# A mixture-of-experts layer: when the expert output buffer may be written again

## What was changed

Before, ACT writes the `ye` of slot t-1 once the scatter of slot t-2 is stored. After, it does so once the scatter of slot t-3 is stored, which is the one that read the same half of the buffer. PE's and POOL's instructions, the buffers and the order of ACT's work stay as they are; POOL still waits for the scatter ahead.

```diff
                     if before:
                         act.wait_ge(y_done, t)
-                        if not (isinstance(t, int) and t < 2):
-                            act.wait_ge(y_stored, 16 * (t - 1))
+                        if not (isinstance(t, int) and t < 3):
+                            act.wait_ge(y_stored, 16 * (t - 2))
                         act.activation(ye[:, 1 - k], p_y[:], ACT.Copy, scale=slot_weight[:, bass.ds(t - 1, 1)]
                                        ).then_inc(y_out, 1)
```

## The program it belongs to

```python
xn = layernorm(x)
# 8 experts, hidden width 352; each token goes to its 2 best experts
topk_w, topk_idx = top_k(softmax(xn @ gate_w), 2)
g = silu(einsum('td,edh->teh', xn, w_gate)) * einsum('td,edh->teh', xn, w_up)
routed = einsum('teh,ehd,te->td', g, w_down, comb)     # comb: the two weights of a token
shared = silu(xn @ sw_gate) * (xn @ sw_up) @ sw_down
out = x + attention(xn) + routed + shared
```

## Baseline

| | before |
|---|---|
| median of 3 runs | 2209.08 us (2208.24 to 2209.49) |
| the profiled execution: time, span | 2204.69 us, 2202.9 us |
| mean granted clock of PE | 0.982 |
| PE busy in the span | 2122.8 us (96%) |
| ACT busy in the span | 1207.1 us (55%) |
| POOL busy in the span | 1214.3 us (55%) |
| first to last start of L1625 (`ye`) | 1641.5 to 2113.0 us, 71 times |
| L1550, scatter: from issue to landing | 4.6 / 5.1 / 6.9 us (least, median, most) |

### One profiled run, no edit

One profiled execution on the slowest core, in us unless ns is written; L12 is line 12 of the kernel. 1 busy time (PEld: TensorE's weight loads), 2 busy tenths in 40 slices (PEclk: granted clock), 3 DMA queues, 4 the chain that ended last, 5 costly groups with the idle time before them and its releaser, 6 DMA issues.

```text
span 2202.9 us, 35613 instructions
## 1 busy us (share of the span) xinstructions
PE 2122.8 (96%) x11772; PEld 1464.6 (66%) x11772; DVE 1474.3 (67%) x2788; ACT 1207.1 (55%) x2149; POOL 1214.3 (55%) x519
## 2 busy tenths in 40 slices
PE   6999999998899999999999999999989999999999
PEld 5787777776445455555545455454458999999977
DVE  5333333335786777767776677776459999999954
ACT  4222222222255465655655566566669999999941
POOL 3122111112277798997988899899844444444410
PEclk9999999999799999999999999999999999999999
DMA  7322332341500202011030011001047644444477
GB/s 231 120 96 91 101 110 82 120 126 51 111 20 21 59 21 54 20 40 40 21 73 21 20 40 40 11 6 45 13 154 194 149 82 79 76 77 80 76 241 237
DMA packets 106582, 178.79 MB, mean 81 GB/s; under 512 B 22592, under 2 KB 32832, under 8 KB 106080
## 3 DMA queue, kind: packets, MB, share of 16 engines
q1 hardware_dynamic: 83408, 130.61, 20.4%
q0 software_dynamic: 18448, 38.24, 9.6%
q10 hardware_dynamic: 4608, 8.39, 1.0%
HBM read 104.95 MB, written 71.70 MB: 80 GB/s over the span
## 4 chain that ended last, share of the span: by engine, by line
PE 61%; DVE 6%; POOL 3%; DMA 2%; SPq 1%; issue 1%; ACT 1%; ACTq 0%; DVEq 0%; POOLq 0%
PE p_sc L1374 12%; PE p_o L1398 11%; PE p_prep L1350 10%; PE p_yr L1701 6%; PE p_ur L1690 6%; PE p_gr L1690 6%; PE p_a L1785 4%; DVE chunk_max L1264 2%; PE p_prep L1424 2%; POOL prob_sum L1185 2%; SPq L1131 1%; PE p_prep L1415 1%; DVE masked_scores L1267 1%; DVE masked_scores L1274 1%; DMA y_scratch<-ye,slot_token_and_weight 1%
## 5 line engine op out<-in xcount | busy, mean ns | idle before, releaser
L1185 POOL TENSOR_TENSOR prob_sum<-prob_sum,probs 128x2048 f32<-128x2048 f32 (+1 forms) x172 | 782.5, 4549 | 164.1 <-ACT probs L1231 125.1
L1231 ACT ACTIVATE probs<-p_sc 128x512 f32<-128x512 f32 x960 | 521.9, 601 | 354.2 <-PE p_sc L1374 240.5
L1264 DVE TENSOR_REDUCE chunk_max<-p_prep 128x1 f32<-128x1024 f32 x256 | 303.0, 1216 | 79.8 <-PE p_prep L1350 79.4
L1267 DVE CUSTOM_DVE_ANT_0 masked_scores<-p_prep,masked_tail 128x640 f32<-128x640 f32 (+3 forms) x256 | 252.5, 1019 | 89.4 <-PE p_prep L1350 89.3
L1550 POOL DMA_INDIRECT y_scratch<-ye,slot_token_and_weight x71 | 129.8, 1828 | 250.8 <-ACT ye L1625 250.8
L1398 PE MATMUL p_o<-probs,v_all 128*32 128x512 f32 (+3 forms) x2304 | 266.8, 535 | 0.1
L1635 DVE TENSOR_TENSOR gu_lr<-weights,gu_hr 128x704 fp32r<-128x704 f32 x284 | 240.6, 888 | 6.8 <-ACT gu_hr L1580 4.4
L1374 PE MATMUL p_sc<-q_rest,k_early 98*128 98x512 f32 x524 | 213.0, 439 | 4.1 <-DMA q_rest<-max_T 4.1
L373 POOL TENSOR_TENSOR hT_l<-hf,hT_h 128x512 fp32r<-128x512 f32 x40 | 51.9, 1296 | 296.7 <-ACT hT_h L434 296.7
L1580 ACT ACTIVATE gu_hr<-weights 128x704 fp32r x284 | 208.8, 787 | 8.3 <-PE p_ur L1690 5.7
L1350 PE MATMUL p_prep<-k_early,q_rest 96*128 96x512 f32 (+2 forms) x608 | 189.1, 398 | 19.0 <-DVE chunk_max L1264 12.0
(11 more groups left out here) (220 smaller groups left out, 4143.7 us busy)
## 6 DMA issues: line engine op xcount, KB each, us to landing
q_rest<-q_columns_scratch SPq DMA_DIRECT2D x84, 256.0 KB, 4.5
q_columns_scratch<-qT_h SPq DMA_DIRECT2D x32, 256.0 KB, 2.0
q_columns_scratch<-qT_l SPq DMA_DIRECT2D x32, 256.0 KB, 2.1
xr<-in_L_attn_x SPq DMA_DIRECT2D x32, 256.0 KB, 2.9
xn_scratch<-xn SPq DMA_DIRECT2D x8, 1024.0 KB, 5.4
y_scratch<-y_sb SPq DMA_DIRECT2D x32, 256.0 KB, 2.0
attention_scratch<-o_sb SPq DMA_DIRECT2D x32, 256.0 KB, 5.0
y_in<-y_scratch SPq DMA_DIRECT2D x32, 256.0 KB, 4.1
```

The source lines that it names most:

```text
L1185: pool.tensor_tensor(total, total, probs_of(g)[:, t0:HG], ALU.add).then_inc(added, 1)
L1231: act.activation(probs_of(g)[:, qt], p_sc[:, n % SC_BANKS], ACT.Exp, scale=SCALE).then_inc(exp_done, 1)
L1264: dve.tensor_reduce(chunk_max[:, b % 2, at:at + 1], bank, AX.X, ALU.max).then_inc(x_read, 1)
L1267: dve.tensor_tensor_reduce(out=masked_scores[:, n % 2, 0:cols], in0=bank[:, 0:cols], in1=mask[:, 2 * QB - cols:2 * QB], scale=1.0, scalar= ...
```

## Timing with the edit

New time over old: 0.9971, so close to no change.

Seven executions of each kernel in turn gave 2202.16 us (2199.48 to 2205.95) with the change and 2209.08 us (2202.89 to 2211.85) without it. The ratio is 0.9971, with a 95% interval of 0.9958 to 0.9985: between 3.3 and 9.3 us faster. The forecast was 2205.4 us.

The account below looks back on a forecast made before the run. The prediction took PE to bound the expert stage nearly throughout, at 6.67 us a slot. Gains of 2.5 + 0.5 + 0.7 = 3.7 us gave 2205.4 us, with a range of 2203.3 to 2207.8 us.

Parts of the forecast that it names:

- seven ACT waits of 9.2 us together: Expert stage: the scatter wait ends last on ACT 7 times in 71 slots; 9.2 us is all the change can remove.
- the longest (4.64 us, before the very last output): Before the very last output: removing this wait gives the last scatter a head start and PE nothing.
- 2.5 us early: First slots: PE needs 35.9 us for five slots, 2.5 us over 5 × 6.67, all counted as gained.
- 0.5 us later: Later waits among the five left after the last two outputs: an estimated gain of 0.5 us.
- 0.7 us at the end: Before the last slot: the last but one output waits 0.69 us ahead of its hidden rows; 0.7 us come off.
- The doubt that the first slots might lose their time to the weights themselves: First slots: the gain is smaller if their time is lost to expert weights still arriving; no size or chance given.
- Nothing is added: Late scatters now wait in POOL, which has slack because it gathers rows several slots ahead; no added cost.
- The strongest way to a slower kernel: POOL, blocked in a scatter, issues gathers late and PE waits for rows: about 2214 us; slower was given 0.03.
- The two things that could push it over 0.2%: All five waits coming back, or PE keeping its clock before the last slot; faster by over 0.2% was given 0.35.
- the five waits in the loop: Waits other than those before the last two outputs, 3.9 us together, mostly in the first slots; all might come back.
- PE keeping its clock at the last slot: Before the last slot: a shorter gap might let PE keep its clock, pushing the gain over 0.2%; no size given.

Follow-up runs that it names:

- second profile of the changed kernel: The changed kernel timed again with no edit, against the kernel before: 2203.74 us against 2208.11 us, ratio 0.9986.
- the kernel before's second profile: The kernel before timed against itself with no edit: 2207.32 us in 12 executions, ratio 0.9995.

## Review

### Why the prediction was right in its mechanism and wrong in its number

**The main cause of the measured outcome.** ACT no longer waits for the last scatter before it writes an output, so it is on time with the hidden rows and weights that PE needs next. That takes 4.2 us out of the expert stage: from the first to the last output's down product 469.9 and 468.8 us in two profiles of the kernel before, 465.7 us in both of the changed one. With the looser wait only in the loop, the loop's whole share came back (460.05 us to the last but one output, against 462.4 to 464.5 us with the old wait) and the end's did not; with it only at the last two outputs, the end's 0.8 us came back and the loop's did not.

**Where PE was bound, and which waits counted: right.** The prediction had PE at 6.67 us a slot nearly throughout, counted seven ACT waits of 9.2 us together, and left the longest (4.64 us, before the very last output) out of the sum. From the last output on the two kernels do take the same, 95.5 and 95.9 us before and 95.3 and 95.8 us with the change. And with the change all slots up to the last but one run at 460.03 / 69 = 6.67 us.

**The terms: 2.5 us early, 0.5 us later, 0.7 us at the end, 3.7 us in all; a little small.** The terms were the time that PE lost in the first slots, an estimate for the later waits in the loop, and the wait before the last slot. The early and later terms together measured 3.4 us on average instead of 3.0, and the end 0.8 us. In the trace that the forecast was read from, PE took 463.46 us from the first to the last but one output, against 460.04 us with the looser wait: 3.4 us lost. The early 2.5 us were right (those five slots take 33.35 us with the change and took 35.9 us), so the later term is the one set too small, 0.9 us instead of 0.5. That the loop's loss is not the same from run to run was missed: in the three profiles with the old wait in the loop PE lost 2.3, 3.4 and 4.5 us, where ACT's waits in the loop add up to 2.4, 3.8 and 4.4 us. All these waits fall before 1740 us, while weights are still being loaded (the last load is issued at 1732 us or before); in the kernel before the scatters took 4.7 to 6.9 us from 1640 to 1745 us, and 4.6 to 5.7 us from 1750 to 2085 us. That the loads make them late is likely but was not tested. I read one trace and took its loss for a constant. The doubt that the first slots might lose their time to the weights themselves did not hold: with the looser wait in the loop and the weights arriving as before, nothing was lost.

**"Nothing is added": right.** The forecast let POOL take over the wait at no cost. POOL did (14.4 us, 3 times, two of them in the last two scatters), and no wait of PE for gathered rows came of it. The strongest way to a slower kernel, gathers issued late behind a blocked scatter, for about 2214 us, did not occur: PE's only listed wait in the stage is the 3.1 us before the last slot. That POOL waits for the scatter ahead at all is what the Trainium skill asks for in "DMA: Bandwidth & Descriptors", Rules for kernel authors: an accumulating DMA must not overlap another write to the same bytes (a token's two experts add to the same row). The trace shows that order kept: the last scatter starts at 2115.79 us, after the one before has landed at 2115.06 us. What would be lost without it is shown by no run here.

**The step that failed: from the sum to "2205.4 us", with a range of 2203.3 to 2207.8 us.** It took 3.7 us off the 2209.08 us of three executions, 1.3 us apart, as if that base were exact, gave the range only to the terms, and so put the spread between executions at nothing. Executions of the kernel before in fact run from 2201.5 to 2214.2 us. The changed kernel's medians were 2202.16 us in 7 executions, 1.1 us below the range, and 2203.74 us in 12, inside it, with ratios of 0.9971 (0.9958 to 0.9985) and 0.9986 (0.9974 to 0.9998). The 4.2 us are 0.19% of 2209, a ratio of 0.9981, and lie within both intervals. The rest of the first difference, 6.9 − 4.2 = 2.7 us, is within the spread of medians; no profile shows a gain outside the stage, though times that scatter so much can't exclude a small one. An estimate of the parts: the median of all 42 executions of the kernel before (7, 23 and 12) is 2207.9 us, 1.2 us under the base, and the terms were 0.5 us too small. That leaves 1.5 of the 3.2 us between 2205.4 and 2202.16 us to chance in the seven executions of the changed kernel. Whether the change is worth more or less than 0.2% is not settled: the stage says 0.19%, the two ratios 0.29% and 0.14%.

**Where the spread arises.** The stage begins between 1637.4 and 1643.2 us in six profiles: two of the kernel before, two of the changed one and one of each half of the edit. Of the 5.6 us between the first profiles of the two kernels, 0.6 us are there at PE's first matmul of the attention stage (554.1 and 554.7 us) and 3.2 us at its first scores for the exponentials (583.6 and 586.8 us). The stretch from 570 to 600 us by engine in the kernel before (length in us; busy us, with the number of instructions, of PE, PEld, DVE, ACT and POOL; PE's granted clock, DMA share, GB/s):

```profile
570.00:600.00 30.00, 25.71 (x122) 12.74 (x121) 23.00 (x46) 9.55 (x16) 7.33 (x3) 0.82 0.58 120
```

and in the first profile of the changed one, which entered the experts 5.6 us later:

```profile
570.00:600.00 30.00, 26.80 (x112) 13.01 (x111) 19.92 (x41) 7.77 (x13) 4.54 (x2) 0.68 0.50 104
```

PE's granted clock was 0.82 and 0.68, and fewer matmuls were done (112 against 122) in more busy time. In the second profile of the changed kernel the clock was 0.88, and that one began the experts at 1638.0 us. So the clock differs between executions of one and the same kernel. The Trainium skill says the same in "TensorE: Matmul & The Clock Gate", Part 1: the number of matmuls at the slow clock varies from run to run of one kernel. The 0.68 and 0.88 of the changed kernel agree with that. That this stretch makes the whole of the spread is not shown: the kernel before's second profile had 0.67 there and began the experts at 1640.0 us.

**The two things that could push it over 0.2%.** All 3.9 us of the five waits in the loop coming back: on average the loop gave back 3.4 us. PE keeping its clock at the last slot: in both profiles of the changed kernel it did not, its first matmul after the 3.1 us gap taking 0.80 us and its clock in the stretch of that product being 0.55 and 0.50.

### What to carry to other kernels

A wait on the last use of a double buffer, where only the use before it conflicts, costs what the in-order engine behind it is late for: read which of its waits stand ahead of work that the bounding engine needs (here 4.2 of 9.2 us), and leave out the one at the very end. Where a change is worth 0.2%, compare the stage between two instructions of the same trace, which repeated to 0.03 us here; the whole time scattered by 12.7 us in one kernel. Set the range of a forecast by the spread of the base first and by the terms second; three executions that agree within 1.3 us do not show that spread.

### What the runs showed of the hardware that was not expected

- A gap of about 3.1 us before the last slot left PE at half clock in both profiles of the changed kernel (first matmul 0.80 us, clock 0.55 and 0.50 in the stretch of the last product), but not when only the last two outputs had the looser wait (0.50 us after 3.07 us, clock 1.00). The time gained by this was lost again: PE came earlier to the combine, stood 2.9 us for the first sum, and its clock then fell to 0.50 for the next 4.8 us.
- The scatter, 256 KB into DRAM with an addition, took 4.5 to 7.1 us from issue to landing in these profiles, median 5.1 or 5.2 us. That includes the 1.5 to 2.4 us of POOL's own instruction. From the start of an output on ACT to the start of its scatter another 0.97 us pass (1662.72 to 1663.69 us in the kernel before). An estimate from these: 5.1 + 0.97 = 6.1 us of the 6.67 us of a slot are taken by the median scatter, and one of more than 6.67 − 0.97 = 5.7 us makes the next output late. In the kernel before no scatter took more than 5.7 us from 1750 to 2085 us, and no output waited there: the old wait was met or missed by tenths of a microsecond.
